# Expert slots that add into the output rows, in place of a combination behind the last slot

## The edit

The stage that makes `x2` stores it straight into `out`. Each slot then gathers its 128 rows of `out` into `acc`, adds its result times a gate per row (`gate`, a column for each slot), and scatters `acc` back; a row that stands for no token has an index past the end, which the scatter leaves out. The next slot's gather waits until the scatter has landed (`sum_st`). The gates are brought into slot order by twenty f32 matmuls ahead of the first slot, with operands that GpSimd and VectorE prepare. The combination, `y_dram` and `x2_dram` go. The raw weights get twelve buffers in place of four, so that an expert's chunks are loaded a whole expert ahead, and the four second-layer chunks are split behind the last slot of the expert before, and no longer in its first slot.

```diff
-        est = [at(f"est{s}", (80, 84, 32, 36)[s], [P, D], F32) for s in range(4)]
+        est = [at(f"est{s}", (80, 84, 32, 36, *range(48, 80, 4))[s], [P, D], F32) for s in range(KD + KF)]
...
             def load_expert(e, slot):
+                first = isinstance(e, int) and e == 1
+                for c in range(NC):
+                    if first and c == 4:
+                        sp.wait_ge(gate_mm, 1)
+                    elif not (first and c > 4):
+                        sp.wait_ge(ew_done, 4 + (KD if first else NC * (e - 1)) + c + 1)
...
-                sp.dma_start(x2_dram[ds(t * P, P), :], x2m[u][:, :]).then_inc(x2_st[u], 16)
+                    sp.dma_start(out[ds(t * P, P), :], x2m[u][:, :]).then_inc(x2_st[u], 16)
...
+            def add_rows(s):
+                if s > 0:
+                    pool.wait_ge(sum_st, 16 * s)
+                pool.indirect_dma_start(out=acc[:, :], out_offset=None, in_=out, in_offset=rows_at(s)).then_inc(acc_ld, 16)
+                pool.wait_ge(sum_ready, s + 1)
+                pool.indirect_dma_start(out=out, out_offset=bass.IndirectOffsetOnAxis(ap=slot_out[:, s:s + 1], axis=0), in_=acc[:, :],
+                                        in_offset=None, bounds_check=N - 1, oob_is_err=False).then_inc(sum_st, 16)
+            gather(0)
+            gather(1)
+            pool.wait_ge(place_ready, TOPK * NT)
+            pool.tensor_copy(oh_row_f[:, :, :], oh_row[:, :, :]).then_inc(rowf_ready, 1)
+            gather(2)
+            for s in range(SLOTS):
+                if s + 3 <= NE:
+                    gather(s + 3)
+                elif s + 3 <= SLOTS:
+                    with pool.If(used >= s + 3):
+                        gather(s + 3)
+                if s < NE:
+                    add_rows(s)
                 else:
+                    with pool.If(used > s):
+                        add_rows(s)
+            wait_alone(pool, sum_st, 16 * used)
...
             def slot_act(s, e, slot, first, convert, very_first=False):
-                if not very_first:
-                    store_y(s - 1)
                 if convert:
-                    for c in range(3 if very_first else EARLY, NC):
-                        if c == KD and not very_first:
-                            act.wait_ge(g2_done, s)
-                        econv_act(act, e + 1, 1 - slot, c, c % 4)
+                    for c in range(3 if very_first else EARLY, KD):
+                        econv_act(act, e + 1, 1 - slot, c)
+                    if not very_first:
+                        act.wait_ge(g2_done, s)
             def expert_act(e, slot, first=False, last=False):
...
+                if not last:
+                    for c in range(KD, NC):
+                        econv_act(act, e + 1, 1 - slot, c)
...
             turn_g(0)
+            pe.wait_ge(rowf_ready, 1)
+            pe.wait_ge(ohg_ready, 1)
+            for q in range(TOPK * NT):
+                mm = pe.matmul(ps[:, 6, 0:SLOTS + 1], oh_row_f[:, q, :], oh_gate[:, q, :], start=(q == 0), stop=(q == TOPK * NT - 1),
+                               skip_group_check=True)
+            mm.then_inc(gate_mm, 1)
...
             def y_out(s, slot):
                 dve.wait_ge(g2_done, s + 1)
-                dve.wait_ge(y_st, 16 * s + 16)
+                if not (isinstance(s, int) and s == 0):
+                    dve.wait_ge(sum_ready, s)
                 dve.scalar_tensor_tensor(y_sb[:, :], banks(4, 2), 1.0 / (G_UP * W_UP), eb[slot][:, 2 * F:], ALU.mult, ALU.add).then_inc(y_ready, 1)
+                dve.wait_ge(y_ready, s + 1)
+                dve.wait_ge(acc_ld, 16 * s + 16)
+                dve.scalar_tensor_tensor(acc[:, :], y_sb[:, :], gate[:, ds(s, 1)], acc[:, :], ALU.mult, ALU.add).then_inc(sum_ready, 1)
             def slot_dve(s, e, slot, other, convert, very_first=False):
...
-                    for c in range(3 if very_first else EARLY, NC):
-                        econv_dve(dve, e + 1, 1 - slot, c, c % 4)
+                    for c in range(3 if very_first else EARLY, KD):
+                        econv_dve(dve, e + 1, 1 - slot, c)
             xgt_low(0)
+            dve.wait_ge(gate_mm, 1)
+            link(dve.tensor_copy(gate[:, :], ps[:, 6, 0:SLOTS + 1]))
             def expert_dve(e, slot, turn, first=False, last=False):
...
+                if not last:
+                    for c in range(KD, NC):
+                        econv_dve(dve, e + 1, 1 - slot, c)
...
-            dve.wait_ge(x2e_ld, 16)
-            for q in range(TOPK * NT):
-                t, k = q // TOPK, q % TOPK
-                rows = LAST if t == NT - 1 else P
-                dve.wait_ge(yg_ld[q % RING], 16 * (q // RING + 1))
-                if k:
-                    dve.wait_ge(y_added, q)
-                dve.scalar_tensor_tensor(x2e[0:rows, t, :], yg[q % RING][0:rows, :], wts[0:rows, k, t:t + 1], x2e[0:rows, t, :],
-                                         ALU.mult, ALU.add).then_inc(y_added, 1)
```

More of the change, by code:

```diff
@@ L68, in build @@
     x1_dram = nc.dram_tensor("x1_scratch", (NP, D), F32, kind="Internal").ap()
-    x2_dram = nc.dram_tensor("x2_scratch", (NP, D), F32, kind="Internal").ap()
     xf_dram = nc.dram_tensor("xf_scratch", (NP, D), F32, kind="Internal").ap()
     cnt_dram = nc.dram_tensor("cnt_scratch", (NP, NP), F32, kind="Internal").ap()
-    y_dram = nc.dram_tensor("y_scratch", (SLOTS * P, D), F32, kind="Internal").ap()
     with ExitStack() as ctx:
@@ L140, in build @@
         slot_sb = sb("slot_sb", [P, SLOTS + 1], I32)
+        slot_out = sb("slot_out", [P, SLOTS + 1], I32)
+        gate = sb("gate", [P, SLOTS + 1], F32)
         base = (nc.sbuf_base + 63) // 64 * 64
@@ L210, in build @@
         eb = [at(f"eb{s}", 20 + 20 * s, [P, 2 * D], F32) for s in range(2)]
-        RING = 8
-        yg = [at(f"yg{q}", 48 + 4 * q, [P, D], F32) for q in range(RING)]
-        x2e = at("x2e", 136, [P, NT, D], F32)
+        acc = at("acc", 28, [P, D], F32)
+        oh_row_f = at("oh_row_f", 52, [P, TOPK * NT, P], F32)
+        oh_gate = at("oh_gate", 62, [P, TOPK * NT, SLOTS + 1], F32)
         ps = ctx.enter_context(nc.psum_tensor("ps", [P, 8, HALF], F32))
@@ L252, in build @@
         place_ready = sem("place_ready"); place_mm = sem("place_mm"); slots_ready = sem("slots_ready")
-        est_ld = [sem(f"est_ld{s}") for s in range(4)]
+        est_ld = [sem(f"est_ld{s}") for s in range(4)] + [sem(f"buf_ld{q}") for q in range(8)]
         ew_hi = sem("ew_hi"); ew_done = sem("ew_done"); eb_ld = [sem(f"eb_ld{s}") for s in range(2)]
@@ L256, in build @@
         g1_done = sem("g1_done"); ab_done = sem("ab_done"); silu_done = sem("silu_done"); hid_ready = sem("hid_ready")
-        hid_mm = sem("hid_mm"); hidt_hi = sem("hidt_hi"); hidt_done = sem("hidt_done"); g2_done = sem("g2_done"); y_ready = sem("y_ready"); y_st = sem("y_st"); y_fill = sem("y_fill")
-        yg_ld = [sem(f"yg_ld{q}") for q in range(RING)]; x2e_ld = sem("x2e_ld")
-        y_added = sem("y_added"); o_st = sem("o_st")
+        hid_mm = sem("hid_mm"); hidt_hi = sem("hidt_hi"); hidt_done = sem("hidt_done"); g2_done = sem("g2_done"); y_ready = sem("y_ready"); sum_ready = sem("sum_ready"); sum_st = sem("sum_st")
+        acc_ld = sem("acc_ld"); rowf_ready = sem("rowf_ready"); ohg_ready = sem("ohg_ready"); gate_mm = sem("gate_mm")
         halves = [W[:, 0:HALF], W[:, HALF:D]]
@@ L331, in fconv_dve, with econv_act, econv_dve @@
                                      ALU.mult, ALU.subtract).then_inc(ew_done, 1)
-        def econv_act(act, e, slot, c, s):
-            act.wait_ge(est_ld[s], 32 * (NC // 4 * e + c // 4 + 1 + (KD // 4 if s < 2 else -(KD // 4))))
+        def econv_act(act, e, slot, c):
+            if isinstance(e, int) and e == 0:
+                act.wait_ge(est_ld[c % 4], 32 * (5 if c % 4 < 2 else 1))
+            else:
+                act.wait_ge(est_ld[c], 32 * (e + (5 if c < 2 else 1 if c < 4 else 0)))
+            s = c % 4 if isinstance(e, int) and e == 0 else c
             act.activation(ew[slot][0][:, c, :], est[s][:, :], ACT.Copy, scale=W_UP).then_inc(ew_hi, 1)
-        def econv_dve(dve, e, slot, c, s):
+        def econv_dve(dve, e, slot, c):
+            s = c % 4 if isinstance(e, int) and e == 0 else c
             dve.wait_ge(ew_hi, (KD + KF) * e + c + 1)
@@ L428, in _, with load_biases @@
                 sp.sem_inc(xf_st[u], 16)
[L429 to L441, removed]
+            def load_biases(e, slot):
                 sp.dma_start(eb[slot][:, 0:F], b1a[ds(e, 1), :].to_broadcast([P, F])).then_inc(eb_ld[slot], 16)
@@ L444, in load_expert @@
                 sp.dma_start(eb[slot][:, 2 * F:], b2[ds(e, 1), :].to_broadcast([P, D])).then_inc(eb_ld[slot], 16)
+            def load_expert(e, slot):
+                first = isinstance(e, int) and e == 1
[4 more added lines that the diff above has]
+                        sp.wait_ge(ew_done, 4 + (KD if first else NC * (e - 1)) + c + 1)
+                    if c < KD:
```

(60 more changed lines are left out.)

## What the kernel has to compute

```python
xn = x * jax.lax.rsqrt(jnp.mean(x * x, axis=-1, keepdims=True) + eps) * ln_w
logits = xn @ Wg + bg
vals, idx = jax.lax.top_k(logits, K)                   # K = 2 of E = 8 experts
topk_w = jax.nn.softmax(vals, axis=-1)
...
def step(acc, params):                                 # for each expert
    a = xf @ W1a_e + b1a_e                             # 1024 -> 512
    b = xf @ W1b_e + b1b_e
    y = jax.nn.silu(a) * b @ W2_e + b2_e               # 512 -> 1024
    return (acc + w_e[:, None] * y, None)
...
x = x + _L0_ffn_ref(_layernorm(x, axis=-1)[None], ...)[0]
```

## The kernel as it stood

| | |
|---|---|
| Time, median of 3 runs | 1328.04 us (1326.09 to 1329.64) |
| Profiled execution, own time | 1328.64 us |
| Its span | 1327.0 us |
| TensorE busy | 1193.7 us (90%) |
| VectorE busy | 792.7 us (60%) |
| ScalarE busy | 389.7 us (29%) |
| Span 849 to 890 us (first slots) | PE busy 28.84 of 41 us, granted clock 0.82 |
| Span 890 to 1277 us (other slots) | PE busy 368.28 of 387 us, granted clock 1.00, DMA share 0.57 |
| Span 1277 to 1327 us (combination) | PE busy 0.00, DVE 27.02, POOL 22.95 of 50 us |

### Profiler output for the unedited kernel

How to read it: one execution, slowest core, us unless ns; L and a number is a source line. 1 busy time by engine, 2 the same in 40 slices (tenths; PEclk the granted TensorE clock), 3 DMA queues, 4 the chain that set the end, 5 groups by cost and what they waited for, 6 DMA issues and landing times.

```text
span 1327.0 us, 19882 instructions
## 1 busy us (share of the span) xinstructions
PE 1193.7 (90%) x6543; PEld 627.6 (47%) x6544; DVE 792.7 (60%) x1321; ACT 389.7 (29%) x583; POOL 140.0 (11%) x155
## 2 busy tenths in 40 slices
PE   5899999999999999989999997569999999999930
PEld 3444565566545444445445555234444444444410
DVE  6774676547633899567874554566456464463336
ACT  5522232213221222222433343154234243341100
POOL 2400000001000424200000000000000000000024
PEclk9999999999999999989999998589999999999975
DMA  6311121111121233221224542487465574662649
GB/s 231 111 32 55 40 70 58 59 39 62 62 72 52 92 135 126 77 64 32 75 99 147 171 158 111 121 286 247 158 234 183 166 251 156 193 216 69 253 137 373
DMA packets 65640, 175.02 MB, mean 132 GB/s; under 512 B 8346, under 2 KB 9162, under 8 KB 65584
## 3 DMA queue, kind: packets, MB, share of 16 engines
q1 hardware_dynamic: 51488, 124.20, 28.2%
q0 software_dynamic: 10784, 38.03, 8.3%
q10 hardware_dynamic: 3312, 12.06, 2.6%
HBM read 132.71 MB, written 41.56 MB: 131 GB/s over the span
## 4 chain that ended last, share of the span: by engine, by line
PE 71%; DVE 9%; DMA 8%; ACT 4%; issue 4%; POOL 1%; ACTq 1%; SPq 1%; DVEq 0%; POOLq 0%
PE ps L291 21%; PE ps L294 21%; PE ps L292 21%; DMA est<-in_W1b 3%; DVE ew L341 3%; PE ps L983 3%; DMA est<-in_W 2%; ACT ew L337 2%; DMA yg<-y_scratch,pos 2%; PE ps L1156 1%; DVE y_sb L1696 1%; POOL yg L650 1%; PE ps L1200 1%; PE ps L1148 1%; DVE stats L1288 1%
## 5 line engine op out<-in xcount | busy, mean ns | idle before, releaser
L291 PE MATMUL ps<-w,xt 128*128 128x512 f16 x480 | 183.4, 382 | 0.0
L292 PE MATMUL ps<-w,xt 128*128 128x512 f16 x480 | 183.2, 382 | 0.0
L294 PE MATMUL ps<-w,xt 128*128 128x512 f16 x480 | 183.0, 381 | 0.0
L291 PE MATMUL ps<-ew,xgt 128*128 128x512 f16 x368 | 141.5, 385 | 1.5 <-DVE xgt L1685 1.5
L292 PE MATMUL ps<-ew,xgt 128*128 128x512 f16 x368 | 141.5, 384 | 0.0
L341 DVE SCALAR_TENSOR_TENSOR ew<-est,ew 128x1024 f16<-128x1024 f32 x88 | 104.2, 1223 | 61.3 <-ACT ew L337 61.0
L337 ACT ACTIVATE ew<-est 128x1024 f16<-128x1024 f32 x88 | 88.5, 1050 | 79.4 <-DMA est<-in_W1b 33.9
L294 PE MATMUL ps<-ew,xgt 128*128 128x512 f16 x368 | 110.6, 382 | 0.0
L624 POOL DMA_INDIRECT xg<-xf_scratch,slot_sb x23 | 21.6, 941 | 661.8 <-PE ps L1200 370.8
L291 PE MATMUL ps<-ew,hidt 128*128 128x512 f16 x184 | 69.7, 379 | 11.5 <-DVE ew L341 8.3
L292 PE MATMUL ps<-h,adj 128*128 128x512 f16 x200 | 76.0, 380 | 0.0
(11 more groups left out here) (263 smaller groups left out, 2069.4 us busy)
## 6 DMA issues: line engine op xcount, KB each, us to landing
est<-in_W1a SPq DMA_DIRECT2D x64, 256.0 KB
est<-in_W1b SPq DMA_DIRECT2D x64, 256.0 KB
est<-in_W SPq DMA_DIRECT2D x32, 512.0 KB
stage<-in_wqkv SPq DMA_DIRECT2D x48, 256.0 KB, 2.7
y_scratch<-y_sb ACTq DMA_DIRECT2D x23, 512.0 KB, 3.3
cnt<-cnt_scratch POOLq DMA_DIRECT2D x10, 640.0 KB, 4.8
cnt_scratch<-cnt_sb POOLq DMA_DIRECT2D x26, 240.0 KB, 2.6
x_in<-in_x SPq DMA_DIRECT2D x10, 512.0 KB, 4.3
```

Source lines behind the costliest of these rows:

```text
L291: pe.matmul(o, lhs[0], rhs[n][0], start=first, stop=False, skip_group_check=True)
L292: pe.matmul(o, lhs[0], rhs[n][1], start=False, stop=False, skip_group_check=True)
L294: mm = pe.matmul(o, lhs[1], rhs[n][0], start=False, stop=last, skip_group_check=True)
```

## Expected

The prediction took the matmul engine to bound the expert stage, busy 368 of 387 us, about 17.6 us a slot. It summed 1328 - 41 + 3 + 9 - 6 = 1293 us, 8 times in 10 between 1284 and 1305.

## Timing with the edit

Change in run time: -3.0%.

The changed kernel takes 1288.05 us, median of 4 runs (1286.01 to 1289.57), beside 1328.28 us for the kernel before in the same comparison: a ratio of 0.9702, 95% interval 0.9688 to 0.9716, 40.2 us less. The forecast was 1293 us. The spans of the two profiled executions differ by 41.5 us (1327.0 and 1285.5).

What follows compares the result with a forecast made beforehand.

Steps and rivals of the forecast that it cites:

- The end: Behind the last slot: 50 us of combination go, about 9 us remain, an end near 1286, 41 us saved.
- The gates: Ahead of the first slot: twenty f32 products take 4.5 us, of which 3 count, since the start also waits for loads.
- The boundaries of the experts: VectorE's 6.1 us against a hidden 5 us transfer: next slot's turn waits about 1.3 us longer at seven boundaries, 9 us.
- The second layer's waits: In the expert stage: the second layer's 8.3 us of waits for converted weights go for the most part, 6 us saved.
- The rival that was named: In the slots: acc transfers landing in 10.5 us make a slot 25.5 us, about 1465 us in all; slower 0.05.

## Afterwards

### Why the prediction was right, and which of its terms were off

**The main cause.** The kernel is 40.2 us faster because the combination behind the last slot is gone. From the last y_sb pass to the end it was 49.9 us with TensorE idle, twenty gathers and twenty additions; it is now 12.5 us, two passes of VectorE and one scatter. With the slots' part of the change alone (each slot adds into the output rows; four weight buffers and the splits as before) the end is 12.4 us and the kernel takes 1300.7 us; with the weight part alone (twelve buffers, the second-layer split moved; the combination stays) the end is 50.3 us and the kernel takes 1318.4 us. The work of adding did not come back as a wait of TensorE: it runs beside the matmuls.

**The end: 41 us saved were forecast, 37.5 measured.** The forecast had 9 us left behind the start of the last y_sb pass: two passes, the descriptor work and a scatter of 5.3 us, priced as a gather. The passes were sized rightly, the scatter too high: it is issued at 1276.61 us, 3.6 us behind the start of y_sb, and lands 2.6 us later, its descriptor work included, having moved 0.04 MB (last line below, of the last 9 us). By that the end would be 6.2 us. But the span goes on for 6.3 us more (1285.5 less 1276.61 and 2.6), in which the profile shows no engine at work; the forecast has no term for it. What fills them was not tried.

```profile
out<-acc,slot_out POOLq DMA_INDIRECT x1, 2.6
```

**The gates: 3 us were forecast, 6.0 measured.** The forecast took a row of sixteen f32 matmuls, 3.58 us, for sixteen products. They were eight: such an f32 product is two instructions in the trace, and the twenty products of the gates show as forty, 8.57 us by the row and about 9 by the right reading of the old one (3.58 / 16 times 40). Nor does the wait for the weights' transfers hide them, for which the forecast took off a third: VectorE waits for the gates (7.0 us) before it splits the first expert's second-layer chunks (from 857.81 us on, before from 851.08), those splits free the buffers, and the loads of the second expert start behind them. With one product for twenty the third slot's turn came 7.5 us earlier, 6.2 of them behind the first turn, and the kernel took 1280.0 us.

**The slots.** From the third turn to the last y_sb pass the kernel before took 403.1 us, with TensorE idle for 20.7; the changed one takes 393.0, with TensorE idle for 11.3. The forecast had two terms here, +9 and -6.

**The boundaries of the experts: 9 us more were forecast, 1.2 us less measured** (the turns' waits at six boundaries sum to 7.9 us, 1.3 each, before to 9.1; with the long wait at the third turn, which the forecast counted as a seventh boundary, they are 17.8 us as before). This is the term that was furthest off. The forecast put four splits and one pass, 6.1 us, in front of the six early splits of VectorE, took off one transfer of 5 us, and charged the rest, 1.3 us, to each of seven boundaries. By its own rows the splits and the pass are 5.9 us (two times 2.36, and 1.22), which leaves 0.9 for each. The mechanism was right in kind, work added against waiting hidden, but the balance was mis-sized. What the kernel before waits for at a boundary are three gaps of VectorE, and the change fills all of them:

```profile
1002.27 1.22 DVE L1696 SCALAR_TENSOR_TENSOR y_sb<-ps,eb 128x1024 f32<-128x1024 f32 x1 [1.92 <-PE ps L294]
1005.56 0.69 DVE L1690 TENSOR_TENSOR hidt<-ps,hidt 128x512 f16<-128x512 f32 x1 [2.07 <-ACT hidt L850]
1006.50 4.63 DVE L341 SCALAR_TENSOR_TENSOR ew<-est,ew 128x1024 f16<-128x1024 f32 x4 [0.25 <-ACT ew L337]
1014.20 2.48 DVE L341 SCALAR_TENSOR_TENSOR ew<-est,ew 128x1024 f16<-128x1024 f32 x2 [3.07 <-ACT ew L337]
1016.60 0.68 DVE L1707 SCALAR_TENSOR_TENSOR ga<-ps,eb 128x512 f32<-128x512 f32 x1
```

Here ga (the bias pass over the first-layer result, ahead of the passes for which the next turn waits) comes 14.3 us behind y_sb, with 2.07 + 0.25 + 3.07 = 5.4 us of waiting in between; in the changed kernel it comes 14.6 us behind, with the room filled by work: 0.3 us later, not 1.3. Over the six boundaries the waits of the turns, which ran from 0.9 to 2.6 us before, are all 1.3 now. So the boundary is no worse, but hardly better either, although its transfers are hidden. The first of the gaps ends with a pass of ScalarE, which in the kernel before first stores y_sb; with the weight part alone, where that store is still made, the six waits sum to 10.6 us. That the boundary is hardly better is the work of the place of the second-layer split: with the twelve buffers kept and those four splits put back into an expert's first slot, the boundary waits vanish, the slots take 382.7 us in place of 393.0, and the kernel takes 1278.2 us. Of the 10.3 us, 7.9 are the waits; TensorE's busy time in the stretch also falls, from 381.67 to 378.88 us, at a granted clock of 1.00 in place of 0.99. By the medians the twelve buffers with the splits left in the first slot are thus worth about 22 us (1300.7, with runs from 1296.5 to 1304.7, to 1278.2), and the move of the split gives back 9.8.

**The second layer's waits: 6 us less were forecast, 8.3 measured** (8.3 to none). Mechanism and size were about right, though the buffers alone would have done it: with the split back in the first slot no such wait returned.

**The rival that was named, a round trip of acc longer than a slot,** did not come about. Gather and scatter landed in 6.5 and 4.1 us at the median, not in the 10.5 of the old final gathers; GpSimd waited 49.5 us in all for a scatter before the next gather, VectorE only 6.3 us for acc, in two slots of 23. (The price put on this rival, 1465 us, is not quite its own sum: 22 times 8 us on top of 1293 are 1469.) DMA: Bandwidth & Descriptors of the Trainium skill, in its Rules for kernel authors, asks for that wait on the first transfer's semaphore when one DMA reads what another wrote. By that rule the round trip is serial as forecast, and the trace agrees: it is 22 waits of 2.3 us on the mean, on GpSimd, while the waits of TensorE in the slots name only xgt and hidt. At the very end it is not quite free: in the kernel with the split back in the first slot, VectorE's last pass waited 1.4 us for acc.

**The sum.** Forecast: -41 + 3 + 9 - 6 = -35 us. Measured on the spans: -37.5 + 6.0 - 10.1 = -41.5 us. The end and the gates came out 3.5 and 3.0 us worse than forecast, the slots 13.1 us better, with the sign of their term reversed: that the time fell within 5 us of the forecast is in part luck.

The two parts do not add exactly: alone they saved 9.3 and 27.0 us (1327.7 less 1318.4 and 1300.7), 36.3 together, and the whole change 40.2. In the slots TensorE's idle time fell by 6.9 us with the weight part alone, rose by 1.1 with the slots' part alone, and fell by 9.4 with both. The profiled slots were even 6.3 us longer with the slots' part alone, but 5.2 of these are matmuls at a lower granted clock (0.98 in place of 0.99), in an execution 4.0 us above the median. ScalarE's splits did wait longer for transfers there, 80.1 us against 51.6; whether that is contention among the transfers or only their later start was not separated.

### What to carry to other kernels

A stage at the end in which the matmul engine is idle is a place to look for time, if its work fits beside the matmuls: here 37.5 of its 49.9 us were won. A serial gather, add and scatter did fit beside a slot of about 17 us, with transfers of 6.5 and 4.1 us; a longer one was not run. When work is moved into a gap, look at the order of the engine that does it: a split moved from a place with slack to one in front of what the next matmul needs cost 9.8 us, about a quarter of what the change had won. Before two stretches are compared, look whether they start at the same time: of the 7.5 us by which the third slot came earlier with one gate product, 1.35 lay ahead of the place of the edit. And count instructions in the trace, not calls in the program, before one row is used to price another.

### What the runs showed of the hardware

The twenty f32 products of the gates show as forty matmuls with forty weight loads, in a stretch (849.0 to 857.6 us) in which the granted clock is 0.50, the level of 1.2 GHz. In the 19 us ahead of it, at the same level, TensorE had been busy for 5.4 us. The view of line 1235 (least, median and greatest ns of one instruction), and the stretch by engine (busy us of PE, PEld, DVE, ACT and POOL, then granted clock, DMA share and GB/s):

```profile
L1235 PEld LDWEIGHTS ps<-oh_gate,oh_row_f x40: 333/333/337, 848.8 to 857.1; 128*128 128x128 f32 x40
L1235 PE MATMUL ps<-oh_gate,oh_row_f x40: 254/394/394, 849.0 to 857.2; 128*128 128x28 f32 x40
```

```profile
849.00:857.60 8.60, 8.60 (x42) 8.49 (x42) 1.38 (x3) 2.53 (x4) 0.95 (x1) 0.50 0.22 63
```

PE and PEld are both busy for nearly the whole stretch. One instruction follows the other every 0.21 us (8.57 / 40), less than the 333 ns of one weight load, so by these records the loads overlap. The router's sixteen matmuls of 8 columns came every 0.22 us at the same granted clock (3.58 us, 825.9 to 829.5 us in the kernel before). So 28 columns took no longer than 8. What the two have in common is the load of 128 x 128 f32 weights ahead of each; that this load sets the pace is likely, but no run varied it.

In the slots (880 to 1273 us, granted clock 0.99) the f32 loads of the turns take 144 ns each, an f16 load 98 (groups by line: busy us and mean ns of one, then idle time):

```profile
L290 PEld LDWEIGHTS ps<-ew,xgt 128*128 128x128 f16 x352 | 34.6, 98 | 39.1 <-issue 0.3
...
L1201 PEld LDWEIGHTS ps<-ident,xg 128*128 128x128 f32 x176 | 20.7, 144 | 23.9 <-DVE xgt L1702 21.0
```

TensorE: Matmul & The Clock Gate of the Trainium skill says, in Weight-path perf modes, that the fast weight load is on for 128 weights whose type is not FP32; by that rule f32 weights load more slowly, and the trace agrees in the direction, 144 against 98 ns; that this mode is the reason is shown by no run here.
